# A transformer tower on one core: masking the transposed scores with zeros on GpSimd, and edge products in two parts

## The chip, the cores and the metric

One core of a Trainium2 chip runs the whole program. The metric is device time in microseconds (us); the kernel before takes 1699.2 us (median of three runs, 1699.05 to 1700.53). PE is the matrix engine (TensorE), PEld its weight loads, DVE VectorE, ACT ScalarE, POOL GpSimd, SP SyncE, which issues most DMAs. "L1003" is a line of the kernel.

## The reference, cut to what matters

```python
def tokens(x, scharr):                       # x: 16 images, 3 x 256 x 256
    gray = einsum('bchw,c->bhw', x, (0.2989, 0.587, 0.114))
    edges = conv2d(gray, scharr, padding='SAME')   # two 3x3 filters
    return abs(edges).sum(axis=1) / 2        # 256 rows of 256: the tokens of an image

h = concat([cls_tok, tokens(x)])             # 257 tokens of width 256
# attention 1: 16 heads of 16, key j <= query i and i - j < 128
# attention 2: rotary embedding, 16 heads on 4 key heads, key j <= query i
scores = where(allowed, Q @ K.T * scale, -inf)
out = softmax(scores) @ V
# then a top-2 mixture of 8 experts
```

## The kernel before, in words

The program has two parts. Part A (until about 1200 us) takes the 16 images through edges, both attentions and the gate; part B (about 1300 us to the end) runs the experts and is not touched by the change.

Part A handles images in two slots. An attention of one image is a *run* of eight *pairs* of heads; there are 32 runs. For each pair p the stages are:

- `s{p}`, `scores`: scores with queries on partitions. A product of `identb` with `mask_s` puts the mask into PSUM, the product of queries and keys is added. DVE (`maxima`, L1316 and L1320) takes row maxima. There is one PSUM bank for the near half and one pair of banks for the far half, so the next pair's scores wait until DVE has read them.
- `mt{n}`, `maxima_T`, once per two pairs: the negative maxima are turned, ACT copies them (`mT`), and SP sends them by DMA into the rows of `qst` that make the second product subtract them.
- `st{p}`, `scores_T`: scores with keys on partitions, for both heads of the pair: a mask product (`identb` with `mask_t`, 384 columns, L1003), a product of 256 columns (L1004), one of 128 (L1006). They wait until ACT has finished the exponential before (`exp`), as there is one pair of banks.
- ACT's exponential (`exponentials`, L756) writes `prob` (768 columns in SBUF, four buffers).
- `pv{g}`, `values`, once per two pairs: the product of `prob` with the values, 16 matrix instructions (L979). It waits for the exponential of pair 2g+1. In the order it stands right behind the scores that follow `st{2g+1}`.

Every engine goes through one written order of stages, in which the work of other images (stages *aside*) stands between the pairs. `run` builds it; the aside steps are in tables, where the number is twice the pair (plus one for "behind `st`"): `EDGES = {3: gray, 8: conv0, 12: conv1, 14: sum1}` and `MIDDLE = {1: o1, 4: tr_o1, 5: out1, 6: norm2, 7: hn, 9: tr_y2, 10: qkv2, 11: rope, 13: qk2}` stand in the runs of attention 2, `FRONT` and `BACK` (qk1, v1, out2, lgt, rank, scatter) in those of attention 1. Runs alternate; one of each kind is one *period*. Engines wait for one another by semaphores, and each executes its own instructions strictly in that order.

GpSimd has in that order the inverse square roots of the normalisations (`rsqrt`, L610: for `sum1`, `out1`, `norm2`, `out2`), the class token's share (L647), half of the rotary embedding (L634 to L639) and the indirect DMAs of the scatter (L657).

Edges: DVE makes `gray` (three instructions). `conv` multiplies three banded weight matrices (f32, 512 columns, L897) with shifted views of `gray`; the neighbours across the border of the two row tiles come from `halo`, six rows filled by six DMAs of SP, and one more product with `edgew` (L901).

Of the kernel before, what the change touches and what calls it, by code (L numbers as in the profile page):

```python
# [7 lines left out]
P = 128  # L8
# [30 lines left out]
GAP = 640  # L39
# [5 lines left out]
CLEARED_FRONT, CLEARED = 10, 20  # L45
CONSTS = 16
# [7 lines left out]
def constants():  # L54
# [14 lines left out]
    ms, mt = [], []  # L69
    for a in range(2):  # L70
        see = win[a]
        c0 = cls & ((q0 + 1 < 128) if a == 0 else True)
        c1 = cls & (a == 1)
        ms.append(grow(np.concatenate([c0, see(q0, s0), c1, see(q1, s0), see(q1, s1)], 1)))
        mt.append(grow(np.concatenate([see(m, k), see(m + P, k), see(m + P, k + P)], 1)))
    mask_s = np.stack(ms, 1)
    mask_t = np.stack(mt, 1)
# [16 lines left out]
    return {"c_shift": shifts, "c_ident": ident, "c_masks": mask_s, "c_maskt": mask_t,  # L94
# [3 lines left out]
def vit_tower(nc, x, cls_tok, scharr, wqkv1, wout1, ln1, ln2, wqkv2, wo2, gate, w13, w2,  # L98
              c_shift, c_ident, c_masks, c_maskt, c_rope, c_prefix, c_small, out):
# [20 lines left out]
    with root:  # L120
# [35 lines left out]
        for s in range(2):  # L156
# [4 lines left out]
            z.gray = sb(A, f"gray{s}", [P, NT, HW + 2])  # L161
            z.halo = sb(A, f"halo{s}", [6, NT, HW])
# [45 lines left out]
        kst.append(sb(A, "kst1", [P, NKV, KC], F32R))  # L208
        yf = sb(A, "yf", [P, NT, D])
        tmpf = sb(A, "tmpf", [P, NT, D])  # L210
        mT = [sb(A, f"mT{n}", [8, 2 * P]) for n in range(2)]
        prob = [sb(A, f"prob{n}", [P, 2, TC]) for n in range(4)]
# [48 lines left out]
        EDGES = {3: ["gray"], 8: ["conv0"], 12: ["conv1"], 14: ["sum1"]}  # L261
# [6 lines left out]
        THIRD_FRONT = {1: ["gray"], 7: ["conv0"], 8: ["conv1"], 11: ["sum1"], 12: ["norm1"], 13: ["tr_y1"],  # L268
                       15: ["qk1", "v1"]}
        FIRST_FRONT = {1: ["gray"], 3: ["conv0"], 4: ["conv1"], 5: ["sum1"], 6: ["norm1"], 7: ["tr_y1"],  # L270
# [36 lines left out]
        FIRST = ([(1, 0, x) for x in ("gray", "cls_norm", "conv0", "cls_turn", "conv1", "cls_qkv", "sum1", "norm1",  # L307
# [147 lines left out]
        def _(sp):  # L455
# [15 lines left out]
            for dst, src in ((rope[:], c_rope), (w_out1[:], wout1), (w_qkv2[:], wqkv2), (w_out2[:], wo2),  # L471
                             (w_gate[:], gate), (lnw[:, 0], ln1), (lnw[:, 1], ln2),
                             (stage[:, 0:2 * SC], c_masks.rearrange("p a c -> p (a c)")),
                             (prob[0][:].rearrange("p u c -> p (u c)"), c_maskt.rearrange("p a c -> p (a c)")),
                             (prob[1][:].rearrange("p u c -> p (u c)")[:, 0:2 * P], c_prefix)):
                sp.dma_start(dst, src).then_inc(sem("const"), 16)
            sp.wait_ge(sem("edgew_clear"), 1)
            for f in range(2):
                for side in range(2):
                    dst = edgew[3 * side:3 * side + 3, f, (P - 1) * side:(P - 1) * side + 1]  # L480
                    sp.dma_start(dst, scharr[f, 0, 2 * side, :].unsqueeze(1)).then_inc(sem("edgew"), 16)
            load(0, 1)
            sp.wait_ge(sem("cleared"), CLEARED_FRONT)

            def halo(i, s):
                z = slots[s]
                sp.wait_ge(sem("gray"), i * 2 + s + 1)
                for dx in range(3):
                    sp.dma_start(z.halo[dx:dx + 1, 1], z.gray[P - 1:P, 0, dx:dx + HW]).then_inc(sem(f"halo{s}"), 16)
                    sp.dma_start(z.halo[3 + dx:4 + dx, 0], z.gray[0:1, 1, dx:dx + HW]).then_inc(sem(f"halo{s}"), 16)  # L490
# [51 lines left out]
            go_through(sp, {"scatter": gate_up_weights, "load": load, "gray": halo, "xn": residual,  # L542
# [44 lines left out]
        def _(pool):  # L587
            pool.memset(edgew[:], 0.0).then_inc(sem("edgew_clear"), 1)
            for z in slots:
                pool.memset(z.gray[:], 0.0).then_inc(sem("cleared"), 1)  # L590
                pool.memset(z.halo[:], 0.0).then_inc(sem("cleared"), 1)
# [3 lines left out]
            steps = 10  # L595
# [55 lines left out]

            def scatter(i, s):
# [46 lines left out]
        def _(act):  # L699
            act.wait_ge(sem("const"), 16 * CONSTS)  # L700
            for dst, src in ((mask_s[:].rearrange("p a c -> p (a c)"), stage[:, 0:2 * SC]),
                             (mask_t[:].rearrange("p a c -> p (a c)"), prob[0][:].rearrange("p u c -> p (u c)")),
                             (prefix[:].rearrange("p a c -> p (a c)"),
                              prob[1][:].rearrange("p u c -> p (u c)")[:, 0:2 * P]),
# [30 lines left out]

            def take(i, s, g, dst, src, scale=1.0):
# [15 lines left out]
            def exponentials(i, s, a, p):  # L752
# [3 lines left out]
                act.activation(prob[p % 4][:], unit[1][:, :, 0:TC], ACT.Exp).then_inc(sem("exp"), 1)  # L756
# [30 lines left out]
            def second_share(i, s):  # L787
# [4 lines left out]
            share = {"cls_turn": lambda i, s: class_turned(), "cls_rest": lambda i, s: class_rest(),  # L792
                     "conv0": lambda i, s: edges(i, s, 0), "conv1": lambda i, s: edges(i, s, 1), "qk1": high1, "v1": values1, "qkv2": rows2, "qk2": high2, "lgt": second_share}
# [51 lines left out]
        def _(pe):  # L845
            pe.wait_ge(sem("const"), 16 * CONSTS)
            pe.wait_ge(sem("bands"), 1)
            pe.wait_ge(sem("edgew"), 64)
# [26 lines left out]
            def class_rest():  # L875
# [13 lines left out]
                pe.wait_ge(sem("masks"), 4)  # L889

            def conv(i, s, f):
# [9 lines left out]
                pe.matmul(gbank(i, s, f"conv{f}")[:], edgew[:, f], z.halo[:], start=False, stop=True)\  # L901
# [752 lines left out]
```

## Time and profile before

| | before |
|---|---|
| median of 3 runs | 1699.2 us |
| profiled execution, its own time | 1701.2 us |
| its span, first to last instruction | 1699.6 us |
| busy PE, PEld | 1401.3, 1056.1 us |
| busy DVE, ACT, POOL | 881.2, 543.0, 399.4 us |
| mean granted clock of TensorE | 0.939 |
| scores_T: L1003, L1004, L1006 busy | 172.6, 199.5, 114.5 us |
| edge products L897 busy | 91.3 us |
| exponentials L756, 256 of them | 207.2 us, mean 809 ns |

Busy times of matrix instructions overlap one another, since each record includes its passage through the array; the distance between the ends of neighbours is what one costs. "L756 ... | 207.2, 809 | 170.8 <-PE unit L1006 163.4" means 207.2 us busy, 809 ns each, 170.8 us idle just before them, of which 163.4 ended by a result of L1006.

### The profile page before, as it was taken

What the parts mean: (1) busy time and instruction counts of PE and PEld (TensorE: products, weight loads), DVE (VectorE), ACT (ScalarE), POOL (GpSimd) and SP (SyncE); (2) the same over time, 40 slices, a digit from 0 to 9 for tenths busy, and PEclk for the clock granted to TensorE, in tenths of its full rate; (3) what the DMA queues carried; (4) which work ended last, traced back from release to release, by engine and by line L of the source; (5) the groups of instructions that cost most, each with busy time, mean ns of one, the idle gap of its engine ahead of it and who ended that gap; (6) DMA issues with size and microseconds to landing.
All of it is one profiled execution on the core that took longest, in us unless ns stands there. A gap on an engine that the chain in (4) does not pass through costs nothing.

```text
span 1699.6 us, 28730 instructions
## 1 busy us (share of the span) xinstructions
PE 1401.3 (82%) x9447; PEld 1056.1 (62%) x9448; DVE 881.2 (52%) x3126; ACT 543.0 (32%) x981; POOL 399.4 (23%) x552
## 2 busy tenths in 40 slices
PE   2576688898898988989988989885607999999994
PEld 0354466667567666666676676664406888888883
DVE  3333366667566666666675666663472333333331
ACT  0121233433334334334343343432242222222221
POOL 6000112121221121221212211211151333333332
PEclk9687899999999999999999999997658999999997
DMA  3222324225234333433342342321344223323224
GB/s 112 75 70 52 98 68 140 80 81 152 69 90 135 95 96 99 125 103 99 100 128 74 109 118 75 97 69 48 121 166 135 47 50 50 50 50 50 50 50 118
DMA packets 74721, 152.65 MB, mean 90 GB/s; under 512 B 14953, under 2 KB 53498, under 8 KB 70202
## 3 DMA queue, kind: packets, MB, share of 16 engines
q1 hardware_dynamic: 60314, 130.76, 26.7%
q0 software_dynamic: 14304, 20.53, 6.5%
q8 instruction: 63, 1.03, 0.3%
q14 instruction: 40, 0.33, 0.1%
HBM read 96.99 MB, written 56.27 MB: 90 GB/s over the span
## 4 chain that ended last, share of the span: by engine, by line
PE 57%; DVE 15%; DMA 10%; issue 5%; ACT 5%; SPq 4%; POOL 3%; POOLq 0%; DVEq 0%; ACTq 0%
PE bank L1114 6%; PE unit L1114 5%; PE bank L929 5%; PE bank L897 5%; DMA qst<-mT 4%; PE bank L979 4%; PE bank L919 3%; PE unit L1003 3%; PE unit L1129 3%; PE bank L1129 3%; PE bank L1016 3%; ACT prob L756 3%; SPq L509 3%; DVE mx L1320 3%; DMA qd<-qhl 2%
## 5 line engine op out<-in xcount | busy, mean ns | idle before, releaser
L756 ACT ACTIVATE prob<-unit 128x768 f32<-128x768 f32 x256 | 207.2, 809 | 170.8 <-PE unit L1006 163.4
L1004 PE MATMUL unit<-qst,kst 128*128 128x256 f32 x512 | 199.5, 419 | 0.0
L1003 PE MATMUL unit<-mask_t,identb 128*128 128x384 bf16 x512 | 172.6, 337 | 11.6 <-DMA qst<-mT 9.5
L1320 DVE TENSOR_REDUCE mx<-unit 128x2 f32<-128x512 f32 (+1 forms) x256 | 174.9, 683 | 4.3 <-PE unit L952 4.3
L941 PE MATMUL bank<-mask_s,identb 128*128 128x260 bf16 x256 | 73.4, 287 | 108.3 <-DVE mx L1316 68.5
L952 PE MATMUL unit<-kst,qst 128*128 128x256 f32 (+1 forms) x512 | 161.9, 375 | 0.0
L951 PE MATMUL unit<-mask_s,identb 128*128 128x256 bf16 (+1 forms) x512 | 140.3, 292 | 17.0 <-DVE mx L1320 10.4
L411 POOL TENSOR_TENSOR idle<-small 128x1 f32<-128x1 f32 x159 | 29.9, 188 | 430.4 <-DVE pos L1508 174.2
L979 PE MATMUL bank<-prob,v 128*17 128x256 f32 (+1 forms) x2048 | 111.3, 336 | 9.9 <-ACT prob L756 8.3
L897 PE MATMUL bank<-gray,band 128*128 128x512 f32 x192 | 91.3, 612 | 32.6 <-DVE gray L1285 32.6
L687 POOL DMA_INDIRECT acc<-yo,orow x72 | 112.6, 1564 | 11.8 <-issue 2.5
L1006 PE MATMUL unit<-qst,kst 128*128 128x128 f32 x512 | 114.5, 224 | 0.0
L945 PE MATMUL bank<-kst,qst 128*128 128x130 f32 x512 | 111.5, 301 | 0.0
L952 PEld LDWEIGHTS unit<-kst,qst 128*128 128x128 f32 x512 | 107.2, 209 | 0.0
L1316 DVE TENSOR_REDUCE mx<-bank 128x2 f32<-128x260 f32 x256 | 107.0, 418 | 0.0
L1004 PEld LDWEIGHTS unit<-qst,kst 128*128 128x128 f32 x512 | 102.6, 200 | 6.5 <-issue 3.9
L738 ACT ACTIVATE mT<-bank 8x256 f32<-8x256 f32 x128 | 46.8, 365 | 181.4 <-PE bank L962 181.3
L941 PEld LDWEIGHTS bank<-mask_s,identb 128*128 128x128 bf16 x256 | 25.4, 99 | 124.5 <-issue 59.9
L1114 PE MATMUL unit<-w13h,xT 128*128 x288 | 100.5, 410 | 1.1 <-DVE xT L1566 1.1
L1114 PE MATMUL bank<-w13h,xT 128*128 x288 | 100.6, 410 | 0.2
L1006 PEld LDWEIGHTS unit<-qst,kst 128*128 128x128 f32 x512 | 98.3, 192 | 0.0
L1315 DVE COPY scls<-bank 128x2 f32<-128x2 f32 x256 | 39.2, 153 | 101.7 <-PE bank L945 99.9
(257 smaller groups left out, 2881.3 us busy)
## 6 DMA issues: line engine op xcount, KB each, us to landing
qst<-qd SPq DMA_DIRECT2D x128, 256.0 KB
kst<-kd SPq DMA_DIRECT2D x64, 258.0 KB, 5.9
qd<-qhl SPq DMA_DIRECT2D x32, 512.0 KB, 2.8
xin<-in_x SPq DMA_DIRECT2D x32, 384.0 KB, 5.2
xt<-hs SPq DMA_DIRECT2D x72, 132.0 KB, 2.1
kd<-khl SPq DMA_DIRECT2D x16, 516.0 KB, 2.9
w13l<-in_w SPq DMA_DIRECT2D x4, 2048.0 KB, 14.1
kst<-kd SPq DMA_DIRECT2D x64, 64.5 KB, 3.1
```

Source lines behind the costliest of these rows:

```text
L687: pool.indirect_dma_start(out=acc, in_=yo[n][:], in_offset=None, compute_op=ALU.add, out_offset=bass.IndirectOffsetOnAxis(ap=orow[n][:, 0: ...
L756: act.activation(prob[p % 4][:], unit[1][:, :, 0:TC], ACT.Exp).then_inc(sem("exp"), 1)
L897: pe.matmul(gbank(i, s, f"conv{f}")[:], band[:, f, dx], z.gray[:, :, dx:dx + HW], start=(dx == 0), stop=False)
L945: ins = pe.matmul(near[:, u * QC:(u + 1) * QC], qst[a][:, n, 0:P], kst[a][:, key_place(n, a), 0:QC], start=False, stop=(u == 1))
L951: pe.matmul(bank[u][:, skip:KC], identb[:], mask_s[:, a, QC + skip:SC], start=True, stop=False)
L952: ins = pe.matmul(bank[u][:, skip:KC], qst[a][:, n, P:2 * P], kst[a][:, key_place(n, a), skip:KC], start=False, stop=True)
L979: ins = pe.matmul(bank[5][32 * j:32 * j + HD + 1, c + t * P:c + 2 * P], z.v[a][:, t, h // rep], w[:, t * 2 * P:2 * P + t * P], start=(t == ...
L1003: pe.matmul(o[:, 0:TC], identb[:], mask_t[:, a], start=True, stop=False)
L1004: pe.matmul(o[:, 0:2 * P], kst[a][:, key_place(n, a), 2:P + 2], qst[a][:, n], start=False, stop=False)
L1006: ins = pe.matmul(o[:, 2 * P:TC], kst[a][:, key_place(n, a), P + 2:KC], qst[a][:, n, P:2 * P], start=False, stop=True)
L1114: ins = pe.matmul(bank[2 + 2 * n + half][:], xT[n][:, part, k * P:(k + 1) * P], w[:, k, bass.ds(e, 1), half * FFN:(half + 1) * FFN], start ...
L1320: dve.tensor_reduce(z.mx[:, 1, heads], far[:, :, skip:KC], AX.X, ALU.max).then_inc(sem("max"), 1)
```

## The change

**Transposed scores.** The mask product of `scores_T` goes. The first of the two remaining products writes two blocks of 128 columns (with a gap between), the second the block between them, so that `prob` is laid out as blocks: keys 0 with queries 0, keys 1 with queries 1, keys 0 with queries 1. The exponential is now taken of forbidden pairs too, and a new stage on GpSimd, `allow`, writes zeros over them: an `affine_select` on 512 columns for each pair of heads and, in attention 1 (its window), another on 256. `values` waits for the semaphore `allowed` instead of `exp`.

**Edge products.** `gray` is split into a rounded part `gray_h` (ACT, a new stage) and a rest `gray_l` (DVE, a new stage), the band likewise into `band_h` and `band_l` (once, at the start). A convolution is nine float32r products instead of three f32 ones, and one float32r product with `edgew` of 70 rows, which hold high times high, low times high and high times low. The halo comes from the split parts, in six DMAs of three rows each, and is now sent at the stage `gray_l` (step 6) and not at `gray` (step 3). The gray and halo buffers are one for both slots.

```diff
-        EDGES = {3: ["gray"], 8: ["conv0"], 12: ["conv1"], 14: ["sum1"]}
+        EDGES = {3: ["gray"], 5: ["gray_h"], 6: ["gray_l"], 8: ["conv0"], 12: ["conv1"], 14: ["sum1"]}
...
+                for row, part in ((0, gray_h), (32, gray_h), (64, gray_l)):
+                    sp.dma_start(halo_rows[row:row + 3, 1].bitcast(F32), three(part[P - 1:P, 0, :].bitcast(F32)))\
+                        .then_inc(sem(f"halo{s}"), 16)
+                    sp.dma_start(halo_rows[row + 3:row + 6, 0].bitcast(F32), three(part[0:1, 1, :].bitcast(F32)))\
+                        .then_inc(sem(f"halo{s}"), 16)
...
+            def allow(i, s, a, p):
+                pool.wait_ge(sem("exp"), order_of(i, s, a) * PAIRS + p + 1)
+                both = prob[p % 4][:, 0:2].rearrange("p b u c -> p (b u) c")
+                ins = pool.affine_select(out=both, in_=both, pattern=[[0, 4], [1, P]], compare_op=ALU.is_ge,
+                                         fill=0.0, base=0, channel_multiplier=-1)
+                if a == 0:
+                    far = prob[p % 4][:, 2]
+                    ins = pool.affine_select(out=far, in_=far, pattern=[[0, 2], [-1, P]], compare_op=ALU.is_ge,
+                                             fill=0.0, base=-1, channel_multiplier=1)
+                ins.then_inc(sem("allowed"), 1)
...
+            allowed = {f"st{n}{a}": lambda i, s, a=a, n=n: allow(i, s, a, n) for a in range(2) for n in range(PAIRS)}
...
+            def gray_high(i, s):
+                act.wait_ge(sem("gray_raw"), i * 2 + s + 1)
+                act.activation(gray_h[:], gray_raw[:], ACT.Copy).then_inc(sem("gray_high"), 1)
...
                 for dx in range(3):
-                    pe.matmul(gbank(i, s, f"conv{f}")[:], band[:, f, dx], z.gray[:, :, dx:dx + HW],
-                              start=(dx == 0), stop=False)
+                    for m, (w, part) in enumerate(((band_h, gray_h), (band_l, gray_h), (band_h, gray_l))):
+                        pe.matmul(gbank(i, s, f"conv{f}")[:], w[:, f, dx], part[:, :, dx:dx + HW],
+                                  start=(dx == 0 and m == 0), stop=False)
                 if f == 0:
                     pe.wait_ge(sem(f"halo{s}"), 16 * 6 * (i + 1))
...
-                pe.wait_ge(sem("exp"), order_of(i, s, a) * PAIRS + 2 * g + 2)
+                pe.wait_ge(sem("allowed"), order_of(i, s, a) * PAIRS + 2 * g + 2)
...
-                    pe.matmul(o[:, 0:TC], identb[:], mask_t[:, a], start=True, stop=False)
-                    pe.matmul(o[:, 0:2 * P], kst[a][:, key_place(n, a), 2:P + 2], qst[a][:, n],
-                              start=False, stop=False)
-                    ins = pe.matmul(o[:, 2 * P:TC], kst[a][:, key_place(n, a), P + 2:KC], qst[a][:, n, P:2 * P],
+                    pe.matmul(o.rearrange("p (b c) -> p b c", b=2)[:, :, 0:P], kst[a][:, key_place(n, a), 2:P + 2],
+                              qst[a][:, n], start=True, stop=False)
+                    ins = pe.matmul(o[:, P:2 * P], kst[a][:, key_place(n, a), P + 2:KC], qst[a][:, n, P:2 * P],
                                     start=False, stop=True)
...
+            def gray_low(i, s):
+                dve.wait_ge(sem("gray_high"), i * 2 + s + 1)
+                dve.tensor_tensor(gray_l[:], gray_raw[:], gray_h[:].bitcast(F32), ALU.subtract).then_inc(sem("gray"), 1)
```

GpSimd's queue in a run of attention 2, before: the scatter of the image before it, the two roots of `out1` and `norm2` (`rstd`, `rr`), the class shares, the rotary half, the root of `sum1` (`rstdf`).

```order
L657 DMA hs<-row,pos 36096x264 x4
L610 TENSOR_TENSOR rstd<-va,small 128x2
L610 TENSOR_TENSOR rr<-vb,small 128x2
L647 TENSOR_TENSOR osum<-vc,pcls 128x2x8x17 x2
L634 TENSOR_TENSOR ra<-qkv,rope 128x320
```

The same queue after the change, from the scatter on:

```order
L675 DMA hs<-row,pos 36096x264 x4
L662 AFFINE_SELECT prob<-prob 128x512 x3
L617 TENSOR_TENSOR rstd<-va,small 128x2
L617 TENSOR_TENSOR rr<-vb,small 128x2
L662 AFFINE_SELECT prob<-prob 128x512
L654 TENSOR_TENSOR osum<-vc,pcls 128x2x8x17 x2
L662 AFFINE_SELECT prob<-prob 128x512 x2
L641 TENSOR_TENSOR ra<-qkv,rope 128x320
L642 TENSOR_TENSOR ra<-qkv,rope 128x320
```

Pairs 0 to 2 are zeroed behind the scatter, pair 3 behind both roots, pairs 4 and 5 behind the class shares. The end of the same run, where pair 6 stands behind the rotary half and pair 7 behind the root of `sum1`:

```order
L645 TENSOR_TENSOR rot<-ra 128x2x8x8 x2
L645 TENSOR_TENSOR rot<-ra 128x2x4x8
L646 COPY v<-qkv 128x8x16
L662 AFFINE_SELECT prob<-prob 128x512
L617 TENSOR_TENSOR rstdf<-vaf,small 128x2
L662 AFFINE_SELECT prob<-prob 128x512 x2
```

The last row is pair 7 and pair 0 of the next run.

TensorE around one edge product, before (scores, `pv`, `mt`, `conv`, `st`):

```order
L979 MATMUL bank<-prob,v 17x256 x4
L979 MATMUL bank<-prob,v 17x128 x4
L962 MATMUL bank<-ident,nm 8x128 x2
L897 MATMUL bank<-gray,band 128x512 x3
L901 MATMUL bank<-halo,edgew 128x512
L1003 MATMUL unit<-mask_t,identb 128x384
L1004 MATMUL unit<-qst,kst 128x256
L1006 MATMUL unit<-qst,kst 128x128
```

The same place after:

```order
L987 MATMUL bank<-ident,nm 8x128 x2
L922 MATMUL bank<-gray_h,band_h 128x512
L922 MATMUL bank<-gray_h,band_l 128x512
L922 MATMUL bank<-gray_l,band_h 128x512
L922 MATMUL bank<-gray_h,band_h 128x512
L922 MATMUL bank<-gray_h,band_l 128x512
L922 MATMUL bank<-gray_l,band_h 128x512
L922 MATMUL bank<-gray_h,band_h 128x512
L922 MATMUL bank<-gray_h,band_l 128x512
L922 MATMUL bank<-gray_l,band_h 128x512
L926 MATMUL bank<-halo,edgew 128x512
L1028 MATMUL unit<-qst,kst 128x2x128
```

Four products have become ten, and the mask product in front of the transposed scores is gone; nothing else changed place on TensorE.

## Rows read from the trace of the kernel before

**Rows 1.** Three stretches: us, then each engine's busy us, granted clock, DMA

```profile
743.60:781.90 38.30, 34.97 (x257) 23.93 (x255) 23.71 (x80) 14.68 (x25) 10.72 (x15) 1.00 0.30 82
...
781.90:809.80 27.90, 24.93 (x218) 20.38 (x216) 19.53 (x77) 11.04 (x21) 2.44 (x3) 1.00 0.46 136
...
140.00:160.00 20.00, 13.26 (x81) 10.73 (x85) 12.05 (x35) 2.37 (x4) 0.00 (x0) 0.67 0.10 21
```

**Rows 2.** TensorE's waits, 400 to 1150 us: total, times, longest

```profile
PE bank L941 <- DVE mx L1316: 51.9, 56, 1.9
...
PE bank L979 <- ACT prob L756: 0.2, 1, 0.2
```

**Rows 3.** The chain of waits: start, us, engine and line (matmuls of scores_T)

```profile
743.05 0.16 PE unit L1003
...
743.39 0.18 PE unit L1003
...
743.57 0.12 PE unit L1004
```

**Rows 4.** The timeline: eight weight loads in a row (start, us, what)

```profile
748.43 0.86 PEld L991 LDWEIGHTS bank<-ident,stage 128*128 128x128 f32 x8
```

**Rows 5.** The chain of waits: one edge product (conv0)

```profile
762.09 2.58 PE bank L897 x6
...
764.67 1.05 PE bank L901 x2
```

**Rows 6.** The timeline: two exponentials and the value product behind them

```profile
743.79 0.81 ACT L756 ACTIVATE prob<-unit 128x768 f32<-128x768 f32 x1 [0.32 <-PE unit L1006]
...
745.57 0.81 ACT L756 ACTIVATE prob<-unit 128x768 f32<-128x768 f32 x1 [0.96 <-PE unit L1006]
...
746.78 0.84 PE L979 MATMUL bank<-prob,v 128*17 128x256 f32 x16
```

**Rows 7.** The groups of instructions on GpSimd: count, busy us, mean ns, idle

```profile
L647 POOL TENSOR_TENSOR osum<-vc,pcls 128x272 f32<-128x272 f32 x48 | 32.4, 689 | 58.6 <-ACT pcls L750 58.6
...
L634 POOL TENSOR_TENSOR ra<-qkv,rope 128x320 f32<-128x320 f32 x16 | 18.7, 1167 | 111.6 <-ACT qkv L738 111.6
...
L639 POOL COPY v<-qkv 128x128 f32<-128x128 f32 x16 | 4.6, 286 | 0.0
...
L590 POOL MEMSET gray<- 128x516 f32 x2 | 1.0, 520 | 0.0
```

**Rows 8.** The timeline: last indirect DMA of a scatter, next value product

```profile
749.42 0.96 POOL L657 DMA_INDIRECT hs<-row,pos  x1 [0.30 <-issue]
...
752.96 0.84 PE L979 MATMUL bank<-prob,v 128*17 128x256 f32 x16
```

**Rows 9.** The timeline around the second value product; idle time in brackets

```profile
760.93 0.84 PE L979 MATMUL bank<-prob,v 128*17 128x256 f32 x16
...
761.53 0.17 DVE L1398 TENSOR_SCALAR vb<-vb 128x2 f32<-128x2 f32 x1
...
761.78 0.69 POOL L610 TENSOR_TENSOR rr<-vb,small 128x2 f32<-128x2 f32 x1 [1.74 <-DVE vb L1398]
```

**Rows 10.** SyncE's timeline: first and last of six halo DMAs

```profile
754.56 0.54 SPq L489 DMA_DIRECT2D halo<-gray  x1
...
757.67 0.59 SPq L490 DMA_DIRECT2D halo<-gray  x1
```

**Rows 11.** The chain of waits: landing of an earlier halo DMA

```profile
103.42 1.68 DMA halo<-gray
```

**Rows 12.** The chain of waits: the third value product

```profile
772.35 0.84 PE bank L979 x16
```

**Rows 13.** The timeline around the fourth value product

```profile
781.96 0.84 PE L979 MATMUL bank<-prob,v 128*17 128x256 f32 x16
...
783.44 0.17 DVE L1364 TENSOR_SCALAR vaf<-stf 128x2 f32<-128x2 f32 x1
...
783.69 0.71 POOL L610 TENSOR_TENSOR rstdf<-vaf,small 128x2 f32<-128x2 f32 x1 [8.50 <-DVE vaf L1364]
```

More of the change, by code:

```diff
@@ L44 @@
 K_TILES = (2, 1)
-CLEARED_FRONT, CLEARED = 10, 20
-CONSTS = 16
+CLEARED_FRONT, CLEARED = 8, 18
+CONSTS = 15
 SKIP = (2, 0)
@@ L208, in vit_tower @@
         kst.append(sb(A, "kst1", [P, NKV, KC], F32R))
+        gray_raw = sb(A, "gray_raw", [P, NT, HW + 2])
+        gray_h = sb(A, "gray_h", [P, NT, HW + 2], F32R)
+        gray_l = sb(A, "gray_l", [P, NT, HW + 2], F32R)
+        halo_rows = sb(A, "halo", [70, NT, HW], F32R)
         yf = sb(A, "yf", [P, NT, D])
@@ L211, in vit_tower @@
         mT = [sb(A, f"mT{n}", [8, 2 * P]) for n in range(2)]
-        prob = [sb(A, f"prob{n}", [P, 2, TC]) for n in range(4)]
+        prob = [sb(A, f"prob{n}", [P, 3, 2, P]) for n in range(4)]
         stage = sb(A, "stage", [P, 1024])
@@ L267, in vit_tower @@
         LOAD = {2: ["load"]}
-        THIRD_FRONT = {1: ["gray"], 7: ["conv0"], 8: ["conv1"], 11: ["sum1"], 12: ["norm1"], 13: ["tr_y1"],
+        THIRD_FRONT = {1: ["gray"], 3: ["gray_h"], 4: ["gray_l"], 7: ["conv0"], 8: ["conv1"], 11: ["sum1"], 12: ["norm1"], 13: ["tr_y1"],
                        15: ["qk1", "v1"]}
-        FIRST_FRONT = {1: ["gray"], 3: ["conv0"], 4: ["conv1"], 5: ["sum1"], 6: ["norm1"], 7: ["tr_y1"],
+        FIRST_FRONT = {0: ["gray"], 1: ["gray_h"], 2: ["gray_l"], 3: ["conv0"], 4: ["conv1"], 5: ["sum1"], 6: ["norm1"], 7: ["tr_y1"],
                        8: ["qk1"], 9: ["v1"], 15: ["queries0", "keys0"]}
@@ L305, in run @@
             return mixed
-        FIRST = ([(1, 0, x) for x in ("gray", "cls_norm", "conv0", "cls_turn", "conv1", "cls_qkv", "sum1", "norm1",
+        FIRST = ([(1, 0, x) for x in ("gray", "gray_h", "gray_l", "cls_norm", "conv0", "cls_turn", "conv1", "cls_qkv", "sum1", "norm1",
                                       "cls_keys", "tr_y1", "qk1", "queries0", "keys0", "v1", "cls_rest")]
@@ L541, in _ @@
                              for a in range(2) for n in range(QUADS)}
-            go_through(sp, {"scatter": gate_up_weights, "load": load, "gray": halo, "xn": residual,
+            go_through(sp, {"scatter": gate_up_weights, "load": load, "gray_l": halo, "xn": residual,
                             "qk1": lambda i, s: store(i, s, 0), "qk2": lambda i, s: store(i, s, 1),
@@ L587, in _ @@
         def _(pool):
-            pool.memset(edgew[:], 0.0).then_inc(sem("edgew_clear"), 1)
+            pool.memset(edgew_raw, 0.0).then_inc(sem("edgew_clear"), 1)
+            pool.memset(gray_raw[:], 0.0).then_inc(sem("cleared"), 1)
+            pool.memset(halo_rows[:].bitcast(F32), 0.0).then_inc(sem("cleared"), 1)
             for z in slots:
-                pool.memset(z.gray[:], 0.0).then_inc(sem("cleared"), 1)
-                pool.memset(z.halo[:], 0.0).then_inc(sem("cleared"), 1)
                 pool.memset(z.v[0][:], 1.0).then_inc(sem("cleared"), 1)
@@ L594, in _ @@
                 pool.memset(z.row[:, :, D:ROW], 0.0).then_inc(sem("cleared"), 1)
-            steps = 10
+            steps = CLEARED_FRONT
             for a in range(2):
```

69 lines of the change are left out of this document (35 added, 34 removed).

## Prediction

> **What bounds the kernel now.** I read first the stretches, then TensorE's waits, then the timeline of one period (two runs, 743.6 to 809.8 us, 66.2 us). In the run of attention 2 TensorE is busy 34.97 of 38.3 us, in the next 24.93 of 27.9, at full granted clock [rows 1]. So TensorE bounds part A, but not by much, and the reader should see who fills the rest: of 750 us it waits 51.9 us for the maxima of DVE and only 0.2 us for an exponential [rows 2]. DVE works 23.71 and 19.53 us in the two runs and goes strictly in order, so at several places it, and not TensorE's own work, sets the next step. Part B is untouched.
>
> **What TensorE saves.** In the chain the results of L1003, L1004, and the next L1003 show 0.18 us for the mask product, 0.12 for 256 columns, 0.06 for 128, so 0.36 us per head [rows 3]. Without the mask product the weight loads show: eight in a row take 0.86 us, 0.107 each [rows 4]. A 128-column product (0.06) no longer covers the next load, so a head costs 0.12 + 0.10 = 0.22 us. Saved: 0.14 us x 32 heads = 4.5 us a period. That is less than the 0.18 us of the product itself. An edge product is now 2.58 + 1.05 us [rows 5]. Of float32r no row here has 512 columns alone; L1004 gives 0.12 us for 256 [rows 3], so 0.22 with 512, and ten are 2.2 us. Saved: 1.4 us per product and, since the 1.05 includes the passage through the array, 1.3 I take: 2.6 us a period. If float32r were no faster per column than f32 (0.86 us for each of the three), nine would cost 7.7; L1004 speaks plainly against it. Together 7.1 us of 66.2.
>
> **What is added.** Sixteen `allow` a period. No row shows an affine select. From below: a memset of 516 columns takes 520 ns, so 0.5 us for 512 and 0.3 for 256. From above: the dearest two-input row, 1167 ns for 320 columns, gives 1.9 and 0.95 us. Between them, the copy (286 ns for 128, memset's start of 0.1 taken off) gives 0.85 us, the class share (689 ns for 272) 1.2 us [rows 7]. I take 1.0 and 0.5, by those two nearest ones: 1.0 us in attention 2, 1.5 in attention 1.
>
> The Trainium skill (GPSIMD Engine Reference, Performance pitfalls) has 2.03 cycles per element for a body that compares and selects, 1.03 unrolled; an estimate from it for 512 columns at its 1.2 GHz is 0.87 us, or 0.44, plus start. No run here shows it yet; by the first the forecast would stay, by the second it would move to the lower end.
>
> The busy time is no problem (POOL is busy 10.7 and 2.4 us in the two runs [rows 1], to which 8 and 12 come). The path is. A value product stands 1.2 us behind the start of the exponential before it: 745.57 and 746.78, with some 0.4 us to spare after the exponential's 0.81 [rows 6]. Now `allow` comes between, and it stands in GpSimd's queue behind things that wait for DVE. I follow one period and write the lateness L of TensorE against the trace, taking both as level at 743.6:
>
> 1. Value product at 746.78: the two last `allow` of attention 1 (1.5 us each) follow the exponential of 743.79 to 744.60 [rows 6]; they are done at 747.65. L = 0.9. The saving of `st7` does not help, the scores between wait for DVE.
> 2. Product at 752.96: the scatter starts only after that `allow`; four indirect DMAs, 0.96 + 0.30 us each [rows 8], with the wait ahead of them 5.3 us, end at 753.0, then pairs 0 and 1: 755.05. L = 2.1.
> 3. Product at 760.93: pair 3 stands behind `rr`, which waits for DVE's `vb`. In the trace `vb` ends at 761.70 and `rr` at 762.47, that is 1.5 us after the product had begun [rows 9], without any lateness. DVE is late by 2.0 here (from `out1`), so `rr` ends at 764.4 and pair 3 at 765.4. L = 4.5.
> 4. conv0: `gray_l` comes after `norm2` on DVE, done at 764.35. Six DMAs are issued 0.62 us apart (754.56 to 757.67) [rows 10], the last lands at best 1.7 us after its issue starts [rows 11]: 769.3 to 770. TensorE has done its nine products at 768.4 and waits for about 1.3 us, which eats the product's saving. L = 4.3. Before, the six were sent 4 us earlier and hidden.
> 5. Product at 772.35 [rows 12]: ACT has the edge's absolute value, the exponential and the copies for `qkv2` ahead as before; then pair 5, 1 us. L = 5.0. GpSimd's rotary half starts after pair 5 and just meets `qk2`. conv1 gives back 1.3, the pairs 0.6: L = 3.1.
> 6. Product at 781.96: pair 7 stands behind `rstdf`, which waits for DVE's `vaf`: 783.61 and 784.40 in the trace [rows 13], now 3.4 later, 787.8, then 1 us: 788.8. L = 6.9.
> 7. In the run of attention 1 only `out2`'s root stands in the way, and there the scores before it wait for DVE anyway. The eight pairs give back 1.0. L = 5.9 at 809.8.
>
> So a period takes 66.2 + 5.9 us: 7.1 saved, 13 of new waits. There are 13 periods with edges (13 x 5.9 = 77), three runs of attention 2 without them or in another place (3 x 3.5 = 10). At the start the split of the band (two instructions of 768 columns, two of `edgew`), `gray_h`, `gray_l` and the later halo: about 5 us, less the 2 that the products save there: 3. The further `edgew` DMAs and the one constant less lie beside DVE's work on the bands. The exponential's other output order costs nothing, it has the same 768 columns. Sum +90 on the profile's own 1701.2 (span 1699.6, 1.6 around it), or on the median of 1699.2: 1789, I say 1790.
>
> The bounds of the select: with 0.5 and 0.3 us the same walk gives L = 3.0 a period (steps 3, 4 and 6 stay, since a root and not the select holds them): 39 + 6 + 3 = 48, or 1747. With 1.9 and 0.95 it gives 14 a period: 182 + 24 + 3, or 1908.
>
> **Rivals.**
>
> *Faster, TensorE's work decides.* The new waits take the place of the waits for DVE (51.9 of 750 us, so 4.6 a period) and DVE, less pressed, finishes its roots' inputs earlier, so that pairs 3 and 7 are zeroed in time. Then half of the 7.1 us remains (the savings of steps 1 and 2 are still lost to DVE): 16 x 3.5 = 56, or 1643 us. For it: TensorE is at 90% busy. Against it: in rows 9 and 13 the root ends 1.5 and 2.4 us after the value product had begun, before any select. It decides if the new waits are under 7.1 us a period.
>
> *GpSimd itself is the bound.* The select costs the upper bound or more: 2.85 us per pair in attention 1 against a pair every 27.9/8 = 3.5 us. 1900 us. For it: the 1167 ns row. Against it: that row reads two inputs in runs of 8.
>
> *The clock falls.* With waits of 1 to 3 us, TensorE is busy about 30 of 44 us in a run of attention 2. Of 140 to 160 us, where it was busy 13.26 of 20, the granted clock was 0.67 [rows 1], so part of the time at 1.2 GHz. If a third of that run's 30 us of products is at this level, 10 us more work, half of it inside waits: 5 us x 14 = 70 more, 1860 us. Against it: in the period shown the clock stays at 1.00 through all of TensorE's waits, and the new waits are short and apart. The Trainium skill (TensorE: Matmul & The Clock Gate, Part 1) says that an idle stretch brings half rate back; by it alone this rival would hold in each run with such a gap, and the row of 140 to 160 us agrees that it happens in this kernel.
>
> *The change does not do its work.* If the waits came out as in the walk but float32r were dear, (7.7 us for nine products), it would be 2 x 5.5 us x 16 more, 1965 us; under 1 in 100.
>
> **How the numbers follow.** Forecast 0.69, faster 0.12, GpSimd bound 0.08, clock 0.08, nothing or a mixture near zero 0.03. The likeliest gives 1790, its own range 1745 to 1850. The range 1735 to 1865 holds the forecast nearly whole and the clock case; left out are most of the faster case and GpSimd as the bound. A measurement of this kernel tells 0.2%, some 3.4 us, from no change. Faster 0.12, same 0.03, slower 0.85.
>
> **What the new profile would show.** Step 1 and 2: value products idle before them, ended by POOL's select, some 1 us in attention 2's first one. Steps 3 and 6: the two selects behind `rr` and `rstdf` end 1 us after those, and the product begins right then. Step 4: "DMA halo" as what ends a wait of about 1 us before L926 of conv0, none before conv1. TensorE's waits for DVE's maxima fall from 51.9 us. Heads of `scores_T` 0.22 us apart, ten edge products 2.2 us. The period 72 us. I am wrong if value products hardly wait, or the select is far from 1 us.

## The result: 1825.6 us, 7.3% slower

| | median | range, runs | ratio to before (95%) |
|---|---|---|---|
| before, beside it | 1699.9 us | 1699.1 to 1704.7, 4 | |
| after | 1825.6 us | 1824.4 to 1827.5, 4 | 1.073 (1.071 to 1.076) |

The profiled execution of after took 1826.8 us (span 1825.1). The forecast was 1790, its range 1735 to 1865: the sign and the range held, and 36 us of the size were missed.

The page of after: busy us with share and count, the granted clock in 40 slices, and three groups (busy us, mean ns, then idle time before them and what ended it):

```profile
PE 1391.7 (76%) x8999; PEld 1082.1 (59%) x9000; DVE 931.1 (51%) x3146; ACT 541.0 (30%) x996; POOL 600.0 (33%) x934
...
PEclk9676789989889888898988989899755999999997
...
L662 POOL TENSOR_SCALAR_AFFINE_SELECT prob<-prob 128x512 f32<-128x512 f32 x256 | 162.4, 637 | 579.4 <-ACT prob L779 579.2
...
L1004 PE MATMUL bank<-prob,v 128*17 128x256 f32 (+1 forms) x2048 | 134.1, 389 | 121.1 <-POOL prob L662 104.4
```

GpSimd is busy a third of the time and is idle 579 us ahead of its selects, waiting for exponentials. So it is not full. The harm is in the last group: value products (L1004, in before L979) stood 104.4 us waiting for a select. The clock, which the stretches of before show at 1.00 in the middle [rows 1], is 0.8 to 0.9 in most slices here.

TensorE's waits in the middle (400 to 1150 us), total, times, longest:

```profile
PE bank L1004 <- POOL prob L662: 66.9, 40, 3.0
PE bank L966 <- DVE mx L1348: 57.7, 60, 1.7
PE bank L1004 <- POOL prob L666: 4.8, 20, 0.3
```

The wait for the select is new. The wait for DVE's maxima was 51.9 us in as long a stretch [rows 2] and did not shrink.

From one `sum1` to the next, mean of six, a period is 66.7 us before and 75.1 after. (The prediction's 66.2 was one of them, cut at other marks.) The starts of the eight value products in it, counted from `sum1`'s addition on DVE, show where the 8.4 us come in. "Late" is after minus before, and the next column is what the prediction's walk adds at that place:

| value product | before | after | late | step: predicted, measured |
|---|---|---|---|---|
| behind pair 7 of attention 2 | 0.3 | 3.4 | 3.1 | 6: +3.8, +3.1 |
| behind pair 1 of attention 1 | 6.6 | 11.6 | 5.0 | none, +1.9 |
| pair 3 | 15.9 | 20.3 | 4.4 | 7: |
| pair 5 | 26.9 | 30.9 | 4.0 | 7: -1.0, -1.0 |
| pair 7 | 31.8 | 36.0 | 4.2 | 1: +0.9, +0.2 |
| behind pair 1 of attention 2 | 38.0 | 42.5 | 4.5 | 2: +1.2, +0.3 |
| pair 3 | 46.0 | 54.3 | 8.3 | 3: +2.4, +3.8 |
| pair 5 | 57.4 | 67.2 | 9.8 | 4, 5: +0.5, +1.5 |
| next `sum1` | 66.7 | 75.1 | 8.4 | 5: -1.9, -1.4 |

The two places behind a root carry most of it, as foretold. The chain of waits of after through two of these places (start, us, what):

```profile
914.21 0.18 DVE vb L1430
914.46 1.07 POOL rr L617
915.53 0.60 POOL prob L662
916.17 1.48 PE bank L1004 x16
917.66 0.52 PE bank L987 x2
918.18 3.84 PE bank L922 x9
...
930.23 2.10 PE bank L922 x9
...
938.79 0.18 DVE vaf L1396
939.05 0.71 POOL rstdf L617
939.75 0.61 POOL prob L662
940.40 1.48 PE bank L1004 x16
941.89 0.52 PE bank L987 x2
```

DVE's variance, GpSimd's root, GpSimd's select, TensorE: in before the value product began ahead of the root [rows 9, 13], here it stands behind it. The chain shows a second thing. Nine edge products take 3.84 us at one place and 2.10 at the other; sixteen value products take 1.48 us, 0.84 in before [rows 12]. The stretches of after (busy us of PE, PEld, DVE, ACT, POOL, then granted clock, DMA share, GB/s) show why:

```profile
863.00:867.00 4.00, 1.68 (x19) 0.68 (x19) 1.79 (x9) 0.13 (x1) 1.31 (x2) 0.63 0.87 213
867.00:871.00 4.00, 4.00 (x22) 3.84 (x21) 1.48 (x4) 1.54 (x3) 0.99 (x2) 0.51 0.36 84
...
906.00:910.00 4.00, 4.00 (x19) 3.47 (x17) 1.31 (x6) 2.27 (x4) 0.63 (x1) 0.70 0.90 237
914.00:918.00 4.00, 1.82 (x19) 0.83 (x20) 2.85 (x9) 0.27 (x1) 1.66 (x2) 0.66 0.01 2
918.00:922.00 4.00, 4.00 (x11) 3.13 (x11) 0.00 (x0) 0.71 (x3) 1.26 (x2) 0.50 0.01 4
922.00:926.00 4.00, 3.76 (x23) 2.81 (x22) 1.52 (x5) 1.98 (x4) 0.64 (x1) 0.99 0.00 0
```

A period has two long waits for a select, 3.03 us ahead of the product behind `rstdf` (at 865.32, and again at 940.40) and 2.49 us ahead of the one behind `rr` (at 916.17). Behind them TensorE works whole stretches at 0.51 and 0.50, which is 1.2 GHz. The third fall of a period, 0.70 from 906 to 910 us, comes behind shorter waits, of 1.01, 0.21 and 0.35 us from 901.8 to 904.4. This was the prediction's rival "the clock falls", with 0.08.

### The profile page after: what moved, and what is told of

Same layout as the page of the kernel before. It is cut to its first block, busy times and chain, and to the rows that moved or that the text cites. A ratio compares the mean times of both kernels' runs of the same rounds, so it can differ in the third digit from the quotient of the medians.

```text
span 1825.1 us, 28245 instructions
## 1 busy us (share of the span) xinstructions
PE 1391.7 (76%) x8999; PEld 1082.1 (59%) x9000; DVE 931.1 (51%) x3146; ACT 541.0 (30%) x996; POOL 600.0 (33%) x934
## 4 chain that ended last, share of the span: by engine, by line
PE 56%; DVE 14%; POOL 12%; issue 6%; ACT 6%; DMA 3%; SPq 2%; POOLq 0%; DVEq 0%; ACTq 0%
PE bank L1004 6%; PE bank L954 5%; PE bank L1138 5%; PE unit L1138 5%; PE bank L922 5%; POOL prob L662 4%; ACT prob L779 3%; POOL hs L675 3%; PE bank L944 3%; PE unit L1153 3%; PE bank L1153 3%; PE unit L1028 3%; PE bank L1040 2%; PE bank L987 2%; DVE mx L1352 2%
## 5 line engine op out<-in xcount | busy, mean ns | idle before, releaser
L662 POOL TENSOR_SCALAR_AFFINE_SELECT prob<-prob 128x512 f32<-128x512 f32 x256 | 162.4, 637 | 579.4 <-ACT prob L779 579.2
L1004 PE MATMUL bank<-prob,v 128*17 128x256 f32 (+1 forms) x2048 | 134.1, 389 | 121.1 <-POOL prob L662 104.4
L977 PE MATMUL unit<-kst,qst 128*128 128x256 f32 (+1 forms) x512 | 166.5, 384 | 0.0
L1028 PE MATMUL unit<-qst,kst 128*128 128x256 f32 x512 | 163.4, 370 | 3.0 <-ACT prob L779 1.9
L1004 PEld LDWEIGHTS bank<-prob,v 128*17 128x17 f32 x2048 | 51.9, 107 | 181.6 <-POOL prob L662 116.3
L976 PE MATMUL unit<-mask_s,identb 128*128 128x256 bf16 (+1 forms) x512 | 145.3, 301 | 16.8 <-DVE mx L1352 10.1
L1030 PE MATMUL unit<-qst,kst 128*128 128x128 f32 x512 | 119.9, 234 | 0.0
L1028 PEld LDWEIGHTS unit<-qst,kst 128*128 128x128 f32 x512 | 108.6, 212 | 14.6 <-ACT prob L779 5.1
L977 PEld LDWEIGHTS unit<-kst,qst 128*128 128x128 f32 x512 | 111.6, 218 | 0.0
L784 ACT ACTIVATE stage<-bank 128x512 f32<-128x512 f32 x64 | 38.2, 597 | 247.4 <-PE bank L1004 247.2
L1030 PEld LDWEIGHTS unit<-qst,kst 128*128 128x128 f32 x512 | 107.4, 210 | 3.8
```

Source lines behind the costliest of these rows:

```text
L662: ins = pool.affine_select(out=both, in_=both, pattern=[[0, 4], [1, P]], compare_op=ALU.is_ge, fill=0.0, base=0, channel_multiplier=-1)
L976: pe.matmul(bank[u][:, skip:KC], identb[:], mask_s[:, a, QC + skip:SC], start=True, stop=False)
L977: ins = pe.matmul(bank[u][:, skip:KC], qst[a][:, n, P:2 * P], kst[a][:, key_place(n, a), skip:KC], start=False, stop=True)
L1004: ins = pe.matmul(bank[5][32 * j:32 * j + HD + 1, c + t * P:c + 2 * P], z.v[a][:, t, h // rep], w[:, 1] if t else w[:, 0:3:2], start=(t == ...
L1028: pe.matmul(o.rearrange("p (b c) -> p b c", b=2)[:, :, 0:P], kst[a][:, key_place(n, a), 2:P + 2], qst[a][:, n], start=True, stop=False)
L1030: ins = pe.matmul(o[:, P:2 * P], kst[a][:, key_place(n, a), P + 2:KC], qst[a][:, n, P:2 * P], start=False, stop=True)
```

## The experiments

All are built from the two kernels; times are medians, with before on the same chip at 1701.0 to 1701.5 us in each batch. P is the period, from `sum1` to `sum1` as above. Every kernel whose label begins with `no_select` leaves out the mask product and the zeros, so that forbidden keys take part in the softmax.

### Each half alone

`scores_only` is before with the diff's lines for `allow`, `prob` and `scores_T`, `edges_only` before with those for `gray_h`, `gray_l`, `band` and `halo`. `no_select` is after with one line less, and one wait turned back:

```diff
-                **allowed,
-                pe.wait_ge(sem("allowed"), order_of(i, s, a) * PAIRS + 2 * g + 2)
+                pe.wait_ge(sem("exp"), order_of(i, s, a) * PAIRS + 2 * g + 2)
```

> The kernel before with the transposed scores changed alone (select on GpSimd, edge products as before). Theory Q (the selects stand in GpSimd's queue behind the scatter and behind two roots, TensorE waits for them, and its clock falls in those waits): the whole loss and more, since the edge saving is missing: 1835 to 1865 us. Rival E (the edge part, with its later halo, the split on ACT and DVE, and the shared buffers, causes half of the loss or more): below 1770 us.

Measured: 1844.7 us, ratio 1.085 (1.081 to 1.090). The masking alone costs 143 us, more than the whole change: the loss is its, and the edge products give some 19 us back.

> The kernel before with the edge products changed alone (mask product kept, value products wait for the exponential). Theory Q: faster than before. 32 products by 1.3 us save 41 us, and with no wait that lowers the clock the halo should now land late by about 1 us at the first product of an image, 16 us: 1670 to 1685 us, with a DMA halo wait of about 1 us to be seen. Rival E: 1750 us or more.

Measured: 1729.8 us, ratio 1.017 (1.013 to 1.021), P 68.8. A miss: this half is 1.7% slower than before when it stands alone. The timeline of `edges_only` at conv0 (start, us, engine and line; in brackets the idle time and what ended it):

```profile
852.26 0.69 DVE L1310 TENSOR_TENSOR gray_l<-gray_raw,gray_h 128x516 fp32r<-128x516 f32 x1
...
852.98 0.71 SPq L498 DMA_DIRECT2D halo<-gray_h  x1
...
855.04 0.39 PE L913 MATMUL bank<-gray_l,band_h 128*128 128x512 f32 x1
...
856.46 0.63 SPq L500 DMA_DIRECT2D halo<-gray_l  x1
...
858.19 0.49 PE L917 MATMUL bank<-halo,edgew 70*128 70x512 f32 x1 [2.76 <-DMA halo<-gray_l]
```

And the stretch behind it (columns as above):

```profile
860.00:864.00 4.00, 4.00 (x13) 2.68 (x13) 1.53 (x5) 1.13 (x3) 0.00 (x0) 0.62 0.01 4
```

The products themselves are as cheap as forecast, 0.23 us apart, where the f32 ones were 2.58 + 1.05 us in all [rows 5]. But six DMAs go out from 852.98 to 856.46, and TensorE waits 2.76 us for the last. This wait happens in each image (27.6 us in ten of them) and eats both products' savings. On top DVE's maxima behind `norm2` come 1.0 us later (49.2 against 48.2 in the table further down), since `rr` takes 1.07 us beside `gray_l` and not 0.69, and the two `row` instructions behind it 716 ns each and not 387; and behind the wait the clock falls, to 0.62 from 860 to 864 us. P rises by 2.1. The clock's share of that is not told apart by a run.

> The changed kernel without the selects: value products wait for the exponential; the forbidden exponentials are not zeroed, so this leaves out the mask of the transposed scores. Theory Q: 72 us of scores_T and about 25 us of edge products are saved, part of it lost to DVE: 1610 to 1650 us, granted clock of the middle back near 1.00, value products without waits. Rival E or a rival by which the block layout or the exponential of forbidden pairs costs: above 1720 us.

Measured: 1718.9 us, ratio 1.013 (1.009 to 1.016). A miss too, for the halo's wait is in it as in `edges_only`. It lies 107 us below after: that is what the selects cost where the change puts them, and only 11 us below `edges_only`: that is all that dropping the mask product, with the new block layout, brought.

### The roots behind the selects

In GpSimd's queue of the repeated middle, the roots of `norm2` and `sum1` go behind the select that they stood ahead of:

```diff
-                for ahead, s, stage in part.order:
+                for ahead, s, stage in roots_later([x for x in part.order if x[2] in stages]) if pool_roots and part is body else part.order:
```

> The changed kernel with one thing moved on GpSimd alone, in the repeated middle: the roots of norm2 and of sum1 stand behind the select that they stood in front of. Theory Q, with the roots as the main price (2.5 and some 4 us of waits a period, and the stretches at 1.2 GHz behind them): 4 to 5 us a period less, 12 periods: 1760 to 1780 us. Rival S (the selects' own time and the scatter in front of them are the price, the roots hardly): 1805 us or more.

Measured: 1781.9 us, ratio 1.049 (1.047 to 1.051), P 71.7, almost inside what was expected. So the order of two short instructions in one queue is worth 44 us, the clock that falls behind their waits included. `PE bank L1020 <- POOL prob L678` falls to 11.7 us in the middle, and what comes late next is the halo, 27.6 us there.

### Filling the waits

Here TensorE gets work that nobody reads, 16 products of 256 columns ahead of three of four value products of attention 2:

```diff
+                if a == 1 and g != 2:
+                    for n in range(FILL):
+                        pe.matmul(bank[5][:, c:c + 2 * P], identb[:], prefix[:].rearrange("p a c -> p (a c)"),
+                                  start=True, stop=True)
```

> The changed kernel with 16 more products of 256 columns (the identity with a constant, into PSUM columns that the value product then overwrites) ahead of three of the four value products in each run of attention 2, in front of the wait for the select: 1.7 us of work at the full clock, 3.4 at half. Theory C (a good part of the loss, about 4 to 5 us a period, is that the granted clock falls in TensorE's waits and the work behind them runs at 1.2 GHz): the clock of the middle rises from 0.89 to 0.95 or more, and although work is added the period falls from 75.1 to 70 to 72 us: 1760 to 1790 us. Rival N (the clock costs little, since what runs at half rate would have waited anyway): 1820 us or more.

Measured: 1782.7 us, ratio 1.048 (1.045 to 1.051): 43 us faster than after, with more work in it. In the trace of `warm`, one period as a stretch (columns as above), and then the timeline at the value product behind `rstdf`:

```profile
831.10:902.70 71.60, 58.91 (x493) 46.23 (x493) 46.04 (x158) 25.38 (x47) 25.74 (x42) 1.00 0.38 108
```

```profile
902.92 1.92 PE L1002 MATMUL bank<-prefix,identb 128*128 128x256 bf16 x16
...
905.42 0.64 POOL L663 TENSOR_SCALAR_AFFINE_SELECT prob<-prob 128x512 f32<-128x512 f32 x1
...
906.11 0.84 PE L1009 MATMUL bank<-prob,v 128*17 128x256 f32 x16 [1.26 <-POOL prob L663]
```

The clock is 1.00 through the period (0.89 in after's), sixteen value products take 0.84 us again, P is 71.6, and the product behind `rstdf` starts where it did, 3.4 us behind `sum1`. What is saved lies behind the wait, not in it: the next value product, behind pair 1 of attention 1, comes at 9.5 us from `sum1` instead of 11.6, which is the +1.9 that no step of the prediction has. So of the 8.4 us a period, at least 3.5 are the clock's and at most 4.9 the waits'. At least, since a filler can cost time itself: behind pair 1 of attention 2, where after waited only 0.35 us, the product comes 0.7 us earlier than in after, when the one before it came 2.2 earlier.

### Mending one thing after another, and why that brought so little

In `edges_early` (from `edges_only`), `no_select_early` (from `no_select`) and `queue_and_halo` (from `roots_later`, with the scatter behind the second select too) the gray stages go earlier:

```diff
-        EDGES = {3: ["gray"], 5: ["gray_h"], 6: ["gray_l"], 8: ["conv0"], 12: ["conv1"], 14: ["sum1"]}
+        EDGES = {1: ["gray"], 3: ["gray_h"], 4: ["gray_l"], 8: ["conv0"], 12: ["conv1"], 14: ["sum1"]}
```

> The edge part alone, with the gray stages earlier in the table (gray at step 1, its split at 3 and 4), so that the six halo DMAs leave one to two pairs of heads ahead of the product. Theory H (the late halo is why the edge part alone did not gain: TensorE waited 2.8 us per image, against 2.6 us saved, and the clock fell behind it): no DMA halo wait in the repeated middle, granted clock 1.00, period 64 to 65 us instead of 69.2, 1660 to 1680 us. Rival G (the split on ACT and DVE and the load that it puts on GpSimd's roots is the price): period above 68 us, 1715 us or more.

Measured: 1703.7 us, ratio 1.000 (0.998 to 1.003). The halo's wait is gone, and nothing is gained on before.

> As roots_later, and on GpSimd alone the scatter's DMAs stand behind the second select of the next run, and the gray stages are at steps 1, 3 and 4. Theory Q and H together: the wait before the first value product of attention 2 (the scatter) and the one for the halo go as well; period 67 to 69 us instead of 71.7, 1715 to 1745 us. Rival S (the selects' own time is what is left, each value product waits for two of them wherever they stand): 1770 us or more.

Measured: 1751.9 us, ratio 1.030 (1.027 to 1.033), 7 us above what was expected.

> As no_select (the mask of the transposed scores is left out), with the gray stages at steps 1, 3 and 4. Theory H: period 63 to 65 us instead of 68.2, 1640 to 1670 us; that is what both savings of TensorE are worth when nothing waits. Rival D (DVE's row maxima, next in line, set the pace): the period stays within 1 us of that of edges_early, so that dropping the mask product gains under 15 us.

Measured: 1697.3 us, ratio 0.997 (0.995 to 0.999). It and `edges_early` end 27 and 24 us above what was expected. Its rival D held: dropping the mask product gains 6 us here. Something common was left, and the starts of DVE's instructions, taken as in the table above, name it:

| us from `sum1` | before | edges_only | edges_early | edges_placed |
|---|---|---|---|---|
| first maxima behind `tmp` | 36.2 | 36.1 | 38.0 | 36.3 |
| `out1` | 42.3 | 42.2 | 45.3 | 42.6 |
| maxima behind `norm2` | 48.2 | 49.2 | 51.1 | 48.4 |
| maxima behind conv0 | 52.4 | 55.3 | 54.0 | 51.2 |
| next `sum1` | 66.7 | 68.8 | 66.9 | 64.1 |

`edges_early` is 3.0 us late at `out1`, ahead of any edge product, and then makes up just this. The timeline of DVE in `edges_early`, where `gray` at step 1 stands ahead of a pair's maxima:

```profile
820.13 0.42 DVE L1300 TENSOR_SCALAR gray_raw<-xin 128x512 f32<-128x512 f32 x1
820.59 0.69 DVE L1302 SCALAR_TENSOR_TENSOR gray_raw<-xin,gray_raw 128x512 f32<-128x512 f32 x1
821.31 0.69 DVE L1305 SCALAR_TENSOR_TENSOR gray_raw<-xin,gray_raw 128x512 f32<-128x512 f32 x1
...
821.99 0.42 DVE L1340 TENSOR_REDUCE mx<-bank 128x2 f32<-128x260 f32 x1
...
829.41 0.69 DVE L1406 TENSOR_TENSOR h<-hf,bank 128x512 f32<-128x512 f32 x1 [4.23 <-PE bank L945]
```

The maxima come 1.8 us late, and DVE then stands idle for 4.23 us ahead of `out1`: it was early work in the wrong idle time. TensorE pays twice for it: its waits for DVE's maxima are 68.9 us in the middle (51.9 in before), the longest 2.5, and the clock of 436 to 950 us is 0.98 where 1.00 was expected. So `gray` went back to step 3, and the two new stages to step 4, into that idle time:

```diff
+        EDGES = {3: ["gray"], 4: ["gray_h", "gray_l"], 8: ["conv0"], 12: ["conv1"], 14: ["sum1"]}
```

> edges_early with one thing moved: gray stays at step 3 as before the change, and both gray_h and gray_l go to step 4, ahead of out1 on DVE. The starts of DVE's instructions, each a mean over six periods counted from the last sum1, put edges_early level with before until step 3 (35.5 us both), 1.8 us late at the next row maxima (38.0 against 36.2) and 3.0 late at out1 (45.3 against 42.3), and level again at the end (66.6 against 66.4). So the products do save 2.8 us a period and gray ahead of a pair's maxima costs 3.0. Theory F (the saving is whole, only gray's place ate it; at step 4 gray_l fits into DVE's wait for out1): 2.5 to 2.8 us less per period, 1650 to 1670 us. Rival G (DVE's maxima and the loop behind them set the period whatever TensorE saves): 1690 to 1705.

Measured: 1668.4 us, ratio 0.981 (0.979 to 0.983), P 64.1. This kernel, the edge half with its stages placed, is faster than before and after. Its timeline:

```profile
797.66 0.63 ACT L749 ACTIVATE gray_h<-gray_raw 128x516 fp32r<-128x516 f32 x1
...
798.32 0.69 DVE L1310 TENSOR_TENSOR gray_l<-gray_raw,gray_h 128x516 fp32r<-128x516 f32 x1 [0.15 <-ACT gray_h L749]
799.04 0.71 SPq L498 DMA_DIRECT2D halo<-gray_h  x1
...
800.26 0.69 DVE L1406 TENSOR_TENSOR h<-hf,bank 128x512 f32<-128x512 f32 x1 [1.24 <-PE bank L945]
```

`gray_l` is done at 799.01, and DVE waits 1.24 us more for `out1`: the stage costs nothing, and the halo's first DMA leaves 1.2 us ahead of `out1`, where in `edges_only` it leaves 4.8 behind it (852.98 against `sum1` at 806.0 plus 42.2).

> queue_and_halo (the whole change, the roots and the scatter behind the selects) with the same move: gray at step 3, gray_h and gray_l at step 4. Theory F: 3 us less per period than the 1752 of that kernel, 1700 to 1720 us, so about the time before. Rival G, or the selects' waits take the place: 1740 to 1755.

Measured: 1703.4 us, ratio 1.001 (1.000 to 1.003). The whole change, with GpSimd's queue and the gray stages placed, is level with before. Its P is 65.0, below the 66.7 of before, and what the like periods gain is lost in the first two (146.3 us against 139.0) and behind the last `sum1` (662.1 us against 650.8).

> no_select_early with the same move; the zeros over forbidden keys are left out here, as is the mask product. Against edges_placed it shows what the mask product is worth when nothing is paid for it. DVE's starts in no_select_early are 0.3 us a period ahead of edges_early, out of 5.0 that TensorE saves in 32 heads. Theory F for the edges gives 1640 to 1660; that the mask's saving is lost to waits for DVE's maxima and for the exponential (one pair of banks) puts it within 10 us of edges_placed; were it worth its 5.0 us, it would be 1575 to 1600.

Measured: 1670.5 us, ratio 0.983 (0.980 to 0.986), within 0.2% of `edges_placed`. Without the mask product P is 63.6 to 63.9 instead of 64.1 to 64.2, by the six periods that are taken: of the 5 us that TensorE saves in 32 heads, 0.6 at most are left. A line of TensorE's waits in the middle, one of the timeline, and stretches (columns as above) say where they go (first `edges_placed`, then `no_select_placed`):

```profile
PE bank L957 <- DVE mx L1340: 49.9, 55, 1.9
...
436.00:950.00 514.00, 457.67 (x3800) 361.57 (x3800) 351.43 (x1257) 209.59 (x377) 105.55 (x144) 1.00 0.39 108
```

```profile
PE bank L953 <- DVE mx L1335: 67.8, 66, 2.2
...
770.45 0.27 PE L953 MATMUL bank<-mask_s,identb 128*128 128x260 bf16 x1 [1.73 <-DVE mx L1335]
...
772.00:774.00 2.00, 2.00 (x20) 1.03 (x13) 0.91 (x3) 0.72 (x2) 0.00 (x0) 0.50 0.00 0
...
436.00:950.00 514.00, 439.83 (x3566) 342.05 (x3569) 353.18 (x1264) 205.23 (x379) 105.23 (x144) 0.98 0.39 109
```

Two things are seen. The waits for DVE's maxima grow by 17.9 us in 750, 1.5 a period, and all of TensorE's idle time by 2.2 (514 us less its busy time, over eight periods). And the clock, 1.00 in `edges_placed`, is 0.98, which over 64 us is some 1.3 us (an estimate): behind the wait of 1.73 us it is at 0.50, where behind one of 1.61 us in `edges_placed` (at 702.52) it stays at 1.00. How the 5 us divide between the two, no run shows. And `full_placed` stands 33 us above `no_select_placed`: this is the price of the selects even in the best of the orders that were tried.

## The prediction against the runs

**The sum, +90, was +126.** Of a period's 8.4 us the walk had 5.9. The twelve like periods (fourth `sum1` to last) lost 100 us, where twelve times 5.9 are 71: 29 of the 36. The rest, 25 us where the prediction has 19, lies ahead of them and behind. The step that failed is the one that kept the clock at 1.00 through all the new waits and gave the fall to a rival at 0.08, because "the new waits are short and apart". Two of them a period are 2.5 and 3.0 us, and behind these and a group of shorter ones the clock falls, to a mean of 0.89 in the period. `warm` gives back 3.5 us a period; with it the walk's 5.9 stands against a measured 4.9 at most. That the range held is in part luck: by the walk's own two points (3.0 with a select of 0.5 us, 5.9 with 1.0) the measured 0.64 us gives about 3.9 a period, an estimate, and by the prediction's own way of adding up some 1760 us in all. A select priced too dear stood in for part of the clock. The rival's own size, 5 us a period, was near; what it lacked was a chance. The Trainium skill (TensorE: Matmul & The Clock Gate, Part 1) says that an idle stretch brings half rate back; the trace agrees, with a clock of 0.50 from 918 to 922 us, behind the wait of 2.49 us that the first timeline of the last section shows at 916.17.

**Steps 3 and 6, the roots: right in what is waited for.** At step 6 +3.1 where +3.8 was said, at step 3 +3.8 where +2.4 was said. Of the latter, 1.3 is there at `out1` already (48.1 us from `sum1` against 42.3, so 5.8 late, behind products 4.5 late); the stretch from 906 to 910 us, ahead of it, has a clock of 0.70. The rest, 2.5, is the step as walked. Inside it two errors cancel: the select is 0.64 us and not 1.0, and `rr` is 1.07 us and not 0.69.

**The select: 637 ns for 512 columns, 405 for 256 in the middle,** between the lower bound and the value taken. The prediction took the value by the two nearest rows [rows 7]; the lower of the two nearest would still have been too dear, and the memset's 520 ns was closer than either. Smaller selects go with smaller steps 1 and 2, +0.2 and +0.3 where +0.9 and +1.2 were said: the order was as walked, and the products wait 0.19 us (for 0.64 + 0.41 us of selects) and 0.35. From the Trainium skill (GPSIMD Engine Reference, Performance pitfalls) the prediction had 0.87 or 0.44 us plus start; the trace lies between the two, and near the lower: its 637 ns less the 0.17 of start worked out below are 0.47.

**Step 4, the halo: right in mechanism, hidden in after.** No wait for the halo shows in after, since the nine products ahead of it begin 2.9 us behind `gray_l`'s end (917.83 and 914.98) and then take 3.84 us at half rate, in which the DMAs land. At full rate it shows, with 2.76 us (`edges_only`) and 1.4 at most (`warm`), where 1.3 was said. Landing was said to be 5.0 to 5.6 us behind `gray_l`'s end and is 5.2 (852.95 to 858.15). The mis-sized term is TensorE's: the walk has it finish the nine products 4.0 us behind `gray_l`'s end, and in `edges_only` it finishes them 2.5 behind (855.43). In after this place is paid by the clock instead.

**The edge products: right,** 2.10 + 0.24 us against 2.58 + 1.05, so 1.3 us each. `edges_placed` cashes all of it: 2.6 us a period.

**The mask product: its size right, its worth wrong.** Two heads cost 0.41 us instead of 0.72, so 0.155 per head where 0.14 was said. But the saving was counted as 4.5 us that offset new waits. With no select at all it is worth 0.6 at most. The walk itself gave back only 1.0 and 0.6 us for pairs, so little of the forecast hung on the 4.5. The forecast that waits for DVE's maxima fall from 51.9 us was wrong: they are 57.7.

**The rivals.** "TensorE's work decides" is out: the value products waited as walked, and the mask product's share goes into waits and the clock. "GpSimd is the bound" is out by its 579 us of waits for exponentials. "Does not do its work" is out by 2.10 us for nine products.

**Left open.** The chain from the mask product to DVE's maxima is read from waits, not tested by a faster DVE. The profiled executions of `full_placed` and `no_select_placed` are 37.4 us apart (33 by medians); 28.5 of them lie between the first `sum1` and the last (994.0 against 965.5 us), 7.5 of these in the first two periods, and 10.4 behind the last; no run splits them further. What makes the clock fall behind one wait and not behind another as long is open too.

## What to carry to other kernels

A stage that is put between a producer and its consumer costs what is queued ahead of it: look up which instruction of that engine's queue waits for a third engine, and place the new stage in front of it; here a select took 0.64 us, and the places of two of sixteen cost 3.4 us a period. A saving counts only at places where the saved engine sets the end; ask at each place who is waited for. When waits are new on TensorE, give the case in which what follows runs at half rate a real chance, and read the granted clock behind each: here it fell behind waits of 3.0, 2.5 and 1.7 us. And put early work into an idle time that the trace shows, not just earlier.

## What the runs showed of the hardware

A root on GpSimd over 128x2 elements is 0.69 us [rows 9] while DVE is idle, and 1.07 us beside a DVE instruction with two inputs in SBUF. The timeline of after:

```profile
914.29 0.69 DVE L1318 TENSOR_TENSOR gray_l<-gray_raw,gray_h 128x516 fp32r<-128x516 f32 x1
914.46 1.07 POOL L617 TENSOR_TENSOR rr<-vb,small 128x2 f32<-128x2 f32 x1 [1.74 <-DVE vb L1430]
...
916.17 1.48 PE L1004 MATMUL bank<-prob,v 128*17 128x256 f32 x16 [2.49 <-POOL prob L662]
```

In `edges_placed`, where `gray_l` stands elsewhere, the mean of this root is back at 689 ns:

```profile
L621 POOL TENSOR_TENSOR rr<-vb,small 128x2 f32<-128x2 f32 x12 | 8.3, 689 | 20.9 <-DVE vb L1422 20.9
```

The same is in before, where the root of `out2` always runs beside `res<-y,h` (L1441), a DVE instruction with two inputs in SBUF too:

```profile
L610 POOL TENSOR_TENSOR rr<-va,small 128x2 f32<-128x2 f32 x11 | 11.9, 1078 | 127.7 <-DVE va L1438 127.7
```

Beside DVE's maxima, with one input, a root is 0.71 us (`rstdf`, [rows 13]). So it goes with the two inputs; what the engines share there, no run shows. And the affine select's time per column was not known ahead: from 405 to 637 ns for 256 more columns are 0.91 ns a column, with 0.17 us of start (an estimate from these two).
